# A graph layer with experts on one core: the second edge stream's bundle in another order, and 112 gathers instead of 160 beside its look-up

## The edit

The bundle's order is changed on four engines, `combine` is cut into `align` (up to the fades' arguments) and `combine` (from the fades on), and the gathers ahead of the stream become 112, in lots of eight, each from the third on behind a wait for two more groups of the look-up. In the new order DVE shifts bundle j right after `align(j-1)` and before the early part; `combine(j-1)` follows the early part, and `scale` stands ahead of the late part. ACT does the row exponential right after the early part's gelus, then the fades' exponential, and the state copies and the marks at the bundle's end. PE puts up to two expert steps (the lead, which ends before a turn) ahead of the score turn. SP stores the late part's expert rows before the states.

```diff
-AHEAD = 160
+AHEAD = 112
...
-                    edge_dst_scores(nc, c, sem, d, ffn, tables, window_hot, lambda pool, n: gather.share(pool, AHEAD))
+                    edge_dst_scores(nc, c, sem, d, ffn, tables, window_hot, gather.ahead)
...
+    def ahead(self, pool, looked):
+        for lot in range(AHEAD // LOT):
+            if lot >= 2:
+                pool.wait_ge(looked, 2 * (lot - 1))
+            self.share(pool, LOT)
...
+    def lead(self, j):
+        kinds = [kind for kind, *_ in self.part(j, 0)[0:2]]
+        return kinds.index("turn") if "turn" in kinds else len(kinds)
...
                 experts.sync(sp, j, 0)
+                experts.sync(sp, j, 1)
                 if j:
                     keep_states(j - 1)
-                experts.sync(sp, j, 1)
...
             def bundle(j, first):
+                experts.tensor(pe, experts.part(j, 0)[:experts.lead(j)])
                 pe.wait_ge(packed, j + 1)
...
-                experts.tensor(pe, j, 0)
+                experts.tensor(pe, experts.part(j, 0)[experts.lead(j):])
...
+            for j in range(NB):
+                experts.scalar(act, j, 0)
                 act.wait_ge(shifted, 2 * (j + 1))
                 if j:
                     act.wait_ge(w_turned, j)
                 act.activation(WR[:], AR[:], ACT.Exp).then_inc(rows_weighed, 1)
-                experts.scalar(act, j, 1)
+                if j:
+                    fade(j - 1)
...
+                experts.scalar(act, j, 1)
+                if j:
+                    copy_states(j - 1)
+                spread_marks(j)
...
             for j in range(NB):
                 pack(j)
+                if j:
+                    align(j - 1)
+                shift(j)
                 experts.vector(dve, j, 0)
                 if j:
                     combine(j - 1)
                 hot(j, 0)
-                shift(j)
                 hot(j, 1)
+                scale(j)
                 experts.vector(dve, j, 1)
-                scale(j)
                 hot(j, 2)
                 hot(j, 3)
```

More of the change, by code:

```diff
@@ L201, in build_program @@
             with stage(nc) as sem:
-                edge_dst_scores(nc, c, sem, d, gnn, tables, window_hot, scatter.share)
+                edge_dst_scores(nc, c, sem, d, gnn, tables, window_hot, lambda pool, looked: scatter.share(pool, REST))
         with stage(nc) as sem:
@@ L932, in _ @@
         def _(pool):
-            beside(pool, REST)
+            beside(pool, looked)
         @block.sync
@@ L1971, in stored_all, with tensor @@
             sp.wait_ge(self.stored[k], 16 * len(range(k, TILES * self.E, 4)))
-    def tensor(self, pe, j, late):
-        for step in self.part(j, late):
+    def lead(self, j):
+        kinds = [kind for kind, *_ in self.part(j, 0)[0:2]]
+        return kinds.index("turn") if "turn" in kinds else len(kinds)
+    def tensor(self, pe, steps):
+        for step in steps:
             kind, i, e, q = step
@@ L2167, in bundle @@
                 pe.transpose(p_x, XE[:], c.ident[:]).then_inc(w_turned, 1)
-                experts.tensor(pe, j, 1)
+                experts.tensor(pe, experts.part(j, 1))
                 pe.wait_ge(scaled, j + 1)
@@ L2182, in _, with fade, copy_states, spread_marks @@
                 bundle(j, j == 0)
-            experts.tensor(pe, NB, 0)
+            experts.tensor(pe, experts.part(NB, 0))
         @block.scalar
         def _(act):
-            experts.scalar(act, 0, 0)
-            for j in range(NB):
+            def fade(j):
+                act.wait_ge(aligned, j + 1)
+                act.activation(FX[:], FA[:], ACT.Exp).then_inc(faded, 1)
+            def copy_states(j):
                 n = j % 2
+                act.wait_ge(state_summed, j + 1)
+                if j >= 2:
+                    act.wait_ge(states_stored[n], 16 * (j // 2))
+                act.copy(STATES[:, n, :, 0:SUMS].rearrange("p u x -> p x u"), SC[:, n, :, 1:S + 1])
+                act.copy(STATES[:, n, :, SUMS:COLS].rearrange("p u x -> p x u"), CB[:, n, :, 1:S + 1]).then_inc(state_kept, 1)
+            def spread_marks(j):
                 marks, nexts = e.same[:, j, 0:S + 1], e.same[:, j, 1:S + 2]
@@ L2212, in _ @@
                 act.copy(ZW[:, :, SUMS:COLS], p_x.rearrange("p (h u) -> p u h", h=H)).then_inc(joined, 1)
[L2214 to L2221, removed]
+                experts.scalar(act, j, 1)
+                if j:
+                    copy_states(j - 1)
+                spread_marks(j)
+            experts.scalar(act, NB, 0)
+            fade(NB - 1)
+            copy_states(NB - 1)
         @block.vector
@@ L2265, in scale, with align @@
                                   ).then_inc(scaled, 1)
-            def combine(j):
+            def align(j):
                 n = j % 2
@@ L2285, in combine @@
                 dve.tensor_tensor(FA[:], XC[:], CB[:, n], ALU.subtract).then_inc(aligned, 1)
+            def combine(j):
+                n = j % 2
                 dve.wait_ge(faded, j + 1)
@@ L2312, in _ @@
                 hot(j, 0)
-                shift(j)
                 hot(j, 1)
+                scale(j)
                 experts.vector(dve, j, 1)
-                scale(j)
                 hot(j, 2)
                 hot(j, 3)
+            align(NB - 1)
             experts.vector(dve, NB, 0)
```

## The computation

```
h = (x @ W_gat).reshape(M, HEADS, NUM_EXPERTS)
e = leaky_relu(a_src[src] + a_dst[dst], 0.2)
e_max = segment_max(e, dst);  ee = exp(e - e_max[dst]);  denom = segment_sum(ee, dst)
agg = segment_sum(h[src] * (ee / denom[dst]), dst)
scores = layernorm(agg).mean over heads;  top 2 of 4, softmax -> g
out = sum over experts of g * (gelu(x @ W1[e] + b1[e]) @ W2[e] + b2[e])
```

## Baseline

| | us |
|---|---|
| median of 3 runs | 5437.72 |
| range of them | 5435.33 to 5439.48 |
| profiled execution, its own time | 5427.64 |
| its span in the trace | 5425.9 |
| where the change lies in the span | look-up from about 3196, stream from 3440 to 5216 |

### Its profile

The page is one execution under the profiler, slowest core; times in us unless marked ns, Lnnn a source line. Parts: engine busy times, 40 slices in busy tenths (PEclk is TensorE's granted clock), DMA queues, the critical chain, the costliest instruction groups (busy, mean ns, idle before and its releaser), DMA issues. The chain is left out here.

```text
span 5425.9 us, 58167 instructions
## 1 busy us (share of the span) xinstructions
PE 3235.8 (60%) x14771; PEld 2421.9 (45%) x14771; DVE 2985.2 (55%) x6897; ACT 1836.9 (34%) x6008; POOL 3243.9 (60%) x3144
## 2 busy tenths in 40 slices
PE   5627205676666666666655644377777777777720
PEld 4527204455444444444433534255555555555520
DVE  9958315666666777777766685133333333333326
ACT  1100004555555676767655400122222222222200
POOL 0048777777777777777776037666666666664000
PEclk8755557888888888888877655677777777777755
DMA  3128314444444444444433345212112224553017
GB/s 116 63 71 290 96 45 113 113 114 111 112 113 111 121 121 123 122 123 120 110 106 91 99 158 184 61 39 39 34 36 39 39 38 39 39 38 32 29 16 284
DMA packets 326257, 508.01 MB, mean 94 GB/s; under 512 B 101771, under 2 KB 248642, under 8 KB 314077
## 3 DMA queue, kind: packets, MB, share of 16 engines
q0 software_dynamic: 126320, 232.73, 21.6%
q1 hardware_dynamic: 193214, 265.77, 15.1%
q10 hardware_dynamic: 6444, 6.40, 0.3%
HBM read 425.31 MB, written 79.45 MB: 93 GB/s over the span
## 5 line engine op out<-in xcount | busy, mean ns | idle before, releaser
L1422 POOL DMA_INDIRECT gnn_gathered<-gnn_rows,gnn_src x1612 | 1656.8, 1028 | 545.7 <-issue 422.2
L1873 POOL DMA_INDIRECT ffn_gathered<-ffn_rows,ffn_src x1216 | 1241.8, 1021 | 597.2 <-issue 360.2
L1510 PE MATMUL gnn_step_ps<-gnn_scaled,gnn_dst_onehot 128*128 128x260 f32 x3224 | 1121.2, 486 | 597.5 <-DVE gnn_scaled L1604 502.8
L1449 ACT ACTIVATE gnn_scaled<-gnn_gathered,gnn_edge_weights 128x65 f32<-128x65 f32 x4464 | 1129.6, 336 | 506.1 <-PE gnn_step_ps L1510 505.7
L1510 PEld LDWEIGHTS gnn_step_ps<-gnn_scaled,gnn_dst_onehot 128*128 128x128 f32 x3224 | 695.3, 235 | 871.6 <-DVE gnn_scaled L1604 610.6
L1624 DVE TENSOR_TENSOR gnn_sums<-gnn_sums,gnn_step_ps 128x260 f32 x1612 | 680.5, 422 | 239.9 <-PE gnn_step_ps L1510 113.6
L2045 DVE TENSOR_TENSOR exp_out<-exp_out_ps,exp_b 128x256 f32<-128x256 f32 x196 | 83.3, 425 | 996.6 <-PE exp_out_ps L2001 996.6
L1993 PE MATMUL exp_hidden_ps<-exp_xn_turned,exp_w 128*128 128x512 f32 (+1 forms) x832 | 473.4, 702 | 28.7 <-ACT exp_hidden L2024 15.2
L2176 PE MATMUL ffn_sum_ps<-ffn_scaled,ffn_dst_onehot 128*128 128x24 f32 x2432 | 419.7, 337 | 44.9 <-DVE ffn_scaled L2262 44.9
L2176 PEld LDWEIGHTS ffn_sum_ps<-ffn_scaled,ffn_dst_onehot 128*128 128x128 f32 x2432 | 415.1, 272 | 61.0 <-DVE ffn_scaled L2262 61.0
L2001 PE MATMUL exp_out_ps<-exp_w,exp_hidden 128*128 128x256 f32 x1568 | 411.3, 410 | 0.0
(11 more groups left out here) (421 smaller groups left out, 4399.0 us busy)
## 6 DMA issues: line engine op xcount, KB each, us to landing
nn_local_rows_everywhere<-gnn_local_rows SPq DMA_DIRECT2D x52, 1024.0 KB
fn_local_rows_everywhere<-ffn_local_rows SPq DMA_DIRECT2D x40, 1024.0 KB
gnn_gathered<-gnn_rows,gnn_src POOLq DMA_INDIRECT x1612
expert_rows<-exp_out SPq DMA_DIRECT2D x196, 128.0 KB, 1.8
sum_expert_rows<-expert_rows SPq DMA_DIRECT2D x12, 2048.0 KB, 9.2
ffn_gathered<-ffn_rows,ffn_src POOLq DMA_INDIRECT x1216, 2.6
ffn_kept_states<-ffn_states SPq DMA_DIRECT2D x38, 384.0 KB, 2.5
mix_xn_transposed<-xn_transposed SPq DMA_DIRECT2D x98, 128.0 KB
```

The costliest lines, as they stand in the source:

```text
L1422: pool.indirect_dma_start(out=G[:, n, u, :], out_offset=None, in_=d[t + "_rows"], in_offset=bass.IndirectOffsetOnAxis(ap=e.src[:, st:st + ...
L1449: last = act.activation(ZW[:, st % BUF, h * F:(h + 1) * F], G[:, i % 2, u, h * F:(h + 1) * F], ACT.Copy, scale=W[:, i % 2, h, u:u + 1])
L1510: pe.matmul(ps[:, st % BUF, 0:g.row], OH[:, st // PIECE % 2, u % PIECE, :], ZW[:, st % BUF, :], start=True, stop=True).then_inc(multiplied, 1)
L1873: pool.indirect_dma_start(out=self.out[:, j % GATHERED, u, :], out_offset=None, in_=self.rows, in_offset=bass.IndirectOffsetOnAxis(ap=self ...
```

## On the chip

Change in run time: -5.1%.

The changed kernel takes **5160.46 us** (median of 4 runs, 5154.72 to 5170.05) against 5438.6 for the kernel before beside it: ratio 0.9489, 95% interval 0.947 to 0.9507. It is faster by 278 us, where I forecast 316 (5122); the time lies in the range. In two later runs, on two chips, the same kernel came to 5112.94 and 5107.28 us, 0.941 and 0.940 of the kernel before there. The profiled execution took 5154.72 us, its span is 5152.9.

The account below looks back on a forecast made before the run. TensorE was taken to bound the stream, mostly waiting for exponentiated rows. Look-up 60 plus stream 253 us made 313 off the profiled 5427.64: 5114.6, or 5125 on the median's scale; forecast 5122, range 5075 to 5225.

Parts of the forecast that it names:

- its own sign of being wrong: In the stream: the prediction is wrong if VectorE's first wait in a bundle is for gathered rows.
- Look-up: End of the look-up stage: 48 gathers fewer at 1.25 us each, so the stream starts 60 us earlier.
- The wait before the weights: TensorE's wait for exponentiated rows before the late part: falls from 9.14, 9.95, 9.90 to 2.4, 0.7, 0.7 us.
- Scale: TensorE's wait for `scale` before the chunk products, 1.12 us: gone after the reorder.
- B's: Second of three repeating bundles: its opening turn stalls 3.7 us for the normalised tile; net gain 7.2 us.
- A's: First of three repeating bundles: late turn idles some 5 us; net gain 3.0, taken as 2.3 for lower-clock products.
- The clock term: Late part's first up: clock stays high after the shortened idle, gaining 1.4 us in two of every three bundles.
- C: Third of three repeating bundles: gain 11.7 us, taken as 11.3 for a lead at the lower clock.
- the sum of 253: Stream's total gain in us: 12 x (2.3 + 7.2) + 11 x 11.3 + 8.4 + 5 + 1.
- POOL has some 35 us to spare: Stream's end: 1104 gathers at 1.30 us end at 1435, TensorE reaches the last pack at 1473.
- Rival 2: Stream: POOL becomes the bound, gathers held for each one-hot's whole length, pace 1.43 us; 5227 us, 8%.
- Rivals 1, 3 and 4: Stream: turn stalls and clock take more, 5194, 15%; gathers at look-up's pace, 5481, 3%; wait stays, 5378, 3%.

Follow-up runs that it names:

- second run: The changed kernel run again unedited, against the kernel before on the same chip: 5112.94 us, ratio 0.9411.
- half-gather run: Changed kernel with the second stream's odd chunks not gathered, so its result is not the layer's: 4991.05 us, ratio 0.9191 to the kernel before.
- first result: The changed kernel's first measurement, against the kernel before beside it: 5160.46 us, ratio 0.9489.
- compares by chunk: Changed kernel with each one-hot piece made by 8 compares with one number per row, not one two-tensor compare: 5112.04 us, ratio 0.9421 to the kernel before.

## Afterwards

### Why the prediction held, and where its steps failed

The time came out in the range, and the reorder did what the prediction said. But its own sign of being wrong came too: VectorE's first wait in 16 of the 38 bundles is for gathered rows. The prediction had the wrong engine at the end.

**Look-up**: 60 forecast, 58.7 in the trace, 60 alone on the chip. Right. (Before the thirteenth lot stand 96 gathers, not 104; it changes nothing.)

**The wait before the weights**: forecast 2.4, 0.7, 0.7; measured 2.46, 0.73, 0.73. The chain read from the earlier trace rows (gelu, table load, exponential) is what remains. **Scale**: gone, as forecast.

**Costs**: B's turn stall 3.48 (forecast 3.7). A's, forecast at some 5, is 5.1 to 5.2 in four of its eleven bundles and 3.4 to 3.8 in the other seven, as in the bundle above (3.51). B's right, A's a little too dear.

**The clock term was mis-sized.** I counted 1.4 us for one late up in B and in C, and took away part of A's products. The late up came as forecast: 1.88 us where it took 3.39. But with the long wait gone the clock is up in the products too: granted 0.76, 0.88 and 0.68 in the three of them, where it was 0.67, 0.63 and 0.61 (1.00 and 0.50 are its two levels, 2.4 and 1.2 GHz). Their stretches in the changed kernel and in the one before (columns as above):

```profile
3810.20:3819.20 9.00, 9.00 (x65) 9.00 (x64) 3.85 (x7) 3.46 (x6) 7.14 (x7) 0.76 0.34 81
3846.50:3854.40 7.90, 7.90 (x65) 7.90 (x64) 3.85 (x7) 2.20 (x5) 6.38 (x6) 0.88 0.40 105
3879.60:3889.60 10.00, 10.00 (x65) 10.00 (x63) 3.85 (x7) 2.19 (x5) 7.87 (x8) 0.68 0.33 84
```

```profile
4234.70:4245.00 10.30, 10.30 (x64) 10.30 (x65) 3.39 (x5) 0.00 (x0) 8.03 (x8) 0.67 0.18 33
4279.70:4290.60 10.90, 10.90 (x64) 10.90 (x65) 3.07 (x4) 0.00 (x0) 8.32 (x9) 0.63 0.18 32
4327.90:4339.20 11.30, 11.30 (x65) 11.30 (x66) 3.07 (x4) 0.00 (x0) 8.75 (x9) 0.61 0.19 31
```

The products came out 1.35, 3.04 and 1.24 us shorter. Time times granted clock is 7.0 to 7.2 in all six, so the clock accounts for the whole of it. These three bundles are better than most: added up over the 38, the products took 419.7 us before, 369.9 in the changed kernel and 373.1 in its second run, so 47 to 50 us, 1.3 a bundle, that the sum did not have. The half-gather run shows the whole: 37.05 us a bundle, not the 39.3 that the sum of 253 implies. Of these 2.2 us the products are 1.3 and the 0.7 that I took off each A are 0.2; the rest was not traced, beyond A's shorter stalls.

**"POOL has some 35 us to spare" failed.** I took the pace of 1.30 per gather, from a stream of bundles 46.2 us long in which POOL paused for the ring. What VectorE costs the gathers comes per bundle. Added up from the traces (each gather's time above 0.945 us), it was 1.8 us a bundle in the kernel before from the 7th to the 21st pack, 2.4 in the old order with 112 ahead from the 7th to the 13th, where POOL does not pause, and 2.4 to 2.6 in the new order. So the new neighbours (two one-hots now stand back to back, 2.36 us, with `scale` behind them) change little; much the same loss now falls into 37.1 us, and 150 gathers take 200 us, 1.333 each. An estimate from these numbers: (37.1 - 2.5) / 1.25 = 27.7 gathers in a bundle's time, 1.34 each. So POOL ends at 1104 x 1.333 = 1472 after the stream's start, not 1435, and POOL sets the last 16 of the 38 bundles.

The two errors nearly cancel: in the second run of the changed kernel, where the DMA kept up, the last pack stands 4864.46 - 3392.84 = 1471.6 after the first gather, and the forecast had 1473, from TensorE. That 5122 is near 5113 and 5107 is thus luck: the right time by the wrong engine. In the first result the fillers' DMA added its 29 us; no step of the prediction looked at which rows the gathers fetch.

**Rival 2** (POOL becomes the bound) was right about the engine and wrong about the size: 1.333, not 1.43. The trace's collisions say why. Gathers lose the rest of the instruction that they meet, 0.62 us of 0.74 in the row above, not its whole length, and only where one meets it. In 400 us (10.8 bundles of 37.1) of the second run of the changed kernel they lost 27 us, 2.5 a bundle, against the 4.9 of that rival and the 1.4 that I took.

Not every instruction of VectorE does this. SBUF is the memory from which the engines read their tensors, PSUM the one that TensorE writes its products to (names in `_ps`). In the changed kernel a gather beside a product of two tensors, one of them in PSUM, and the next gather, beside the scan of two tensors in SBUF; then, in the run with compares by chunk, a gather beside compares with one tensor in SBUF:

```profile
3650.21 1.51 DVE L2315 TENSOR_TENSOR ffn_chunk_sums<-ffn_sum_ps,ffn_fades 128x320 f32<-128x320 f32 x2 [0.45 <-ACT ffn_fades L2202]
3651.00 0.95 POOL L1880 DMA_INDIRECT ffn_gathered<-ffn_rows,ffn_src  x1 [0.30 <-issue]
3651.98 1.53 DVE L2322 TENSOR_TENSOR_SCAN ffn_window_sums<-ffn_chunk_keep,ffn_chunk_sums 128x660 f32<-128x660 f32 x1
3652.26 2.01 POOL L1880 DMA_INDIRECT ffn_gathered<-ffn_rows,ffn_src  x1 [0.30 <-issue]
```

```profile
3853.35 1.92 DVE L2257 TENSOR_SCALAR ffn_dst_onehot<-iota_row,ffn_local_dst 128x128 f32<-128x128 f32 x9
3854.16 1.07 POOL L1880 DMA_INDIRECT ffn_gathered<-ffn_rows,ffn_src  x1 [0.30 <-issue]
```

The first loses nothing, the second 1.06 of the 1.25 us that the scan still had to run, the third 0.12 of the 0.25 us that its compare had. The same over eight traces of the new order (3500 to 4800): of 1079 gathers that came beside an instruction with an input in PSUM none lost over 0.02 us; beside two tensors in SBUF with 0.2 to 0.25 us left they lost 0.07 us on average, beside the single-tensor compares with as much left 0.11.

The Trainium skill, page "SBUF — State Buffer", section "Who interferes with whom", says that VectorE and GpSimd hold a shared port pair against each other, that a VectorE instruction with two SBUF inputs meets GpSimd's reads, and that one with at most one SBUF input does not, outside the two-port modes. The runs agree on two inputs and on those with one in PSUM. They do not show the compares by chunk free of it; whether those ran in a two-port mode no trace shows. The compares gain because they are short, 0.3 us each: in 400 us they cost the gathers 1.4 to 1.9 us, where the compares of two tensors cost 13 to 16. Cutting the scan, which kept its two tensors, did the same: 1 us in place of 8 to 9.

Rivals 1, 3 and 4 did not come: no products at the low clock throughout, a pace of 1.333 and not 1.66, and the wait went.

### What to carry to other kernels

When a reorder frees the bounding engine, work out the next engine's floor with its pace in the new order, not in the old one: collisions come per bundle, and a shorter bundle spreads them over fewer gathers. Count a clock gain over everything behind the removed wait, not only over the next instruction. And before giving a gather less slack, look at which rows it fetches: padding should point at many rows, and an edit that gains nothing alone may be one of two bounds standing one behind the other.

### What was not expected of the hardware

A gather of 128 copies of one row took ten times the DMA time of a gather of 128 rows (software queue at 84.2% of 16 engines against 7.9%, 1.5 MB each), and slowed other transfers beside it: the 128 KB stores landed after 17.0 and 23.5 us in place of 1.7 to 1.8. How much the fillers take differs from run to run: 63.0% and 53.9% of the DMA in the two later runs of the changed kernel, which kept up (stores landing after 4.0 and 3.6 us), 84.2% in the one that did not, and 41.0% in the kernel before, whose bundles are longer.
